# Attention block: layer norm on ScalarE, the second batch projected beside the first group's maxima, value products in two halves

### What does this kernel compute?

```python
# x (4, 512, 256), ctx (4, 1024, 128); 16 heads of 16
xn = layernorm(x)
q, k, v = heads(xn @ Wq + bq), heads(xn @ Wk + bk), heads(xn @ Wv + bv)
y  = softmax(causal(q k^T * scale)) v
qc, kc, vc = heads(xn @ Wcq + bcq), heads(ctx @ Wck + bck), heads(ctx @ Wcv + bcv)
y += softmax(qc kc^T * scale) vc
x += y @ Wp + bp
x += top-2-of-8 expert feed-forward(layernorm(x))
```

### Which lines change?

Four parts. (1) In the front, ScalarE writes the normalised rows as x times the inverse deviation plus a centring term; VectorE only computes the two per-row columns. GpSimd sets the constant rows of the first stacks only after the first norm. (2) The order of the front is new: the second half of batch 0 is projected among the norms, and all 16 projection jobs of batch 1 are set between the maxima of group 0 (5 among the self units, 11 among the cross units), where 5 jobs of batch 0 and 6 of batch 1 stood. (3) The pieces left for the groups fall from 63 to 48, at five places of a group and no longer six. (4) `weigh` moves to the middle of a step for self blocks and the first cross block; for the other 7 cross blocks it is done as two halves of 256 columns, one in the middle of the step and one at its end.

```diff
-    beside = half_of_batch(0, 1)
-    for u in range(SELF_UNITS):
+    beside = half_of_batch(1, 0) + half_of_batch(1, 1)
+    for u in range(2 * SELF_UNITS):
         items.append(("max", u))
-        if u % 3 == 2:
+        if u < SELF_UNITS and u % 3 == 2 or u >= SELF_UNITS and u % 3 != 0:
             items.append(beside.pop(0))
...
-FRONT_OF_1 = [split_job(1, "q", 0), split_job(1, "k", 0), split_job(1, "kc", 0, 0), split_job(1, "qc", 0),
-              split_job(1, "kc", 0, 1), value_job(1, KS)]
...
-FILL_STEPS = (0, 2, 4, 6, 8, 10)
-FILL_I = 1
-_places = [(n, step) for n in range(NG) for step in FILL_STEPS]
+FILL_AT = {2: GH - 1, 4: GH - 1, 6: GH - 1, 8: 0, 10: 0}
+_places = [(n, step) for n in range(NG) for step in FILL_AT]
...
+                if item[0] == "norm":
+                    b = item[1]
+                    act.wait_ge(centre_ready, b + 1)
+                    if b >= 2:
+                        act.wait_ge(front_ready, front_count(("turn", b - 2, CH - 1)))
+                    for j in range(QT):
+                        ins = act.activation(xn[b % 2][:, j, :], x_in[b][:, j, :], ACT.Identity,
+                                             bias=centre[b][:, j:j + 1], scale=rstd[b][:, j:j + 1])
+                    ins.then_inc(xn_ready, 1)
...
-                for j in range(QT):
-                    ins = dve.tensor_scalar(xn[b % 2][:, j, :], x_in[b][:, j, :], mv[:, j, 0:1], rstd[:, j:j + 1],
-                                            ALU.subtract, ALU.mult)
-                ins.then_inc(xn_ready, 1)
...
-            def weigh(n, step, slot):
+            def weigh(n, step, slot, part=None):
 
                 off = step * P if step < KS else 0
-                first = step in (0, KS)
-                last = step in (KS - 1, STEPS - 1)
+                cols = slice(off, T) if part is None else slice(part * T // 2, (part + 1) * T // 2)
+                first = step in (0, KS) and not part
+                last = step in (KS - 1, STEPS - 1) and part != 0
...
-                    if i == FILL_I and (n, step) in FILL_CHUNK:
-                        fill(*FILL_CHUNK[n, step])
-                    if i == GH - 1 and step >= LAG:
-                        weigh(n, step - LAG, slot)
-                    elif i == GH - 1 and prev:
-                        weigh(n - 1, STEPS - LAG + step, 1 - slot)
+                    behind = (step - LAG) % STEPS
+                    whole = behind <= KS
+                    if i % 2 and (step >= LAG or prev) and not (whole and i > 1):
+                        part = None if whole else i // 2
+                        if step >= LAG:
+                            weigh(n, behind, slot, part)
+                        else:
+                            weigh(n - 1, behind, 1 - slot, part)
+                    if (n, step) in FILL_CHUNK and i == FILL_AT[step]:
+                        fill(*FILL_CHUNK[n, step])
```

More of the change, by code:

```diff
@@ L162, in front_items @@
 def front_items():
[L165 to L170, removed]
@@ L171, in front_items @@
-    beside = half_of_batch(0, 1)
-    for u in range(SELF_UNITS):
+    items = [("stats", 0), ("root", 0), ("norm", 0), split_job(0, "kc", 0, 0), split_job(0, "kc", 0, 1), value_job(0, KS),
+             value_job(0, KS + 2), ("turn", 0, 0), ("turn", 0, 1), ("stats", 1), split_job(0, "q", 0), ("root", 1),
+             split_job(0, "k", 0), ("norm", 1), split_job(0, "qc", 0), ("stats", 2), value_job(0, KS + 4), ("root", 2),
+             value_job(0, KS + 6), ("turn", 1, 0), ("turn", 1, 1), ("norm", 2), value_job(0, 0), ("load_self", 0),
+             ("stats", 3), value_job(0, 2), ("root", 3), split_job(0, "kc", 1, 0), split_job(0, "kc", 1, 1),
+             ("turn", 2, 0), ("turn", 2, 1), ("norm", 3), split_job(0, "q", 1), ("load_cross", 0), split_job(0, "k", 1),
+             split_job(0, "qc", 1), ("load_ctx", 2), ("turn", 3, 0), ("turn", 3, 1)]
@@ L187, in front_items @@
-    assert not beside
-    return items
-FRONT_OF_1 = [split_job(1, "q", 0), split_job(1, "k", 0), split_job(1, "kc", 0, 0), split_job(1, "qc", 0),
-              split_job(1, "kc", 0, 1), value_job(1, KS)]
+        if u == 5:
+            items.append(("load_self", 1))
+        if u == SELF_UNITS - 1:
+            items += [("rows", 0, 0), ("load_cross", 1)]
+    return items + beside + [("load_ctx", 3)]
 LN_STEPS = 2 * QT + ROOT_STEPS
@@ L366, in build_attention @@
         mean_var = [sb(f"mean_var_a{i}", [P, QT, 2]) for i in range(2)]
-        rstd = sb("rstd_a", [P, QT])
+        rstd = [sb(f"rstd_a{b}", [P, QT]) for b in range(B)]
+        centre = [sb(f"centre{b}", [P, QT]) for b in range(B)]
         root = sb("root_a", [P, 3, QT])
@@ L406, in build_attention @@
         ln_step, root_ready, xn_ready = sem("ln_step_a"), sem("root_a_ready"), sem("xn_ready")
+        centre_ready = sem("centre_ready")
         front_ready, hi_ready, lo_ready = sem("front_ready"), sem("hi_ready"), sem("lo_ready")
@@ L521, in store_fill @@
                         begun.append(job)
-                        if job == LAST_CTX[1]:
-                            reached_apart(sp, fill_ready, FILL.index(job) + 1, sp_passed)
-                            load_ctx(3)
             pieces = [(e, which) for e in range(E) for which in range(2)]
@@ L529, in _ @@
                     store_fill(n - 1, (10,))
-                store_fill(n, (0,))
                 reached_apart(sp, scores_ready, (n * STEPS + KS) * GH, sp_passed)
@@ L562, in _ @@
             pool.wait_ge(consts, 1)
+            pool.wait_ge(xn_ready, 1)
             stacks[0].set_ones(pool)
@@ L647, in group @@
                 mask_probs(n, 0)
-                split_fill(n, (0,))
                 mask_probs(n, 1)
@@ L705, in group @@
                             copy_rows(0, n + 1)
-                        if i == FILL_I + 1 and (n, step) in FILL_DONE:
+                        if i == 0 and (n, step) in FILL_DONE and FILL_AT[step] == 0:
                             copy_fill(FILL_DONE[n, step])
+                        if i == 0 and (n, step - 1) in FILL_DONE and FILL_AT[step - 1] == GH - 1:
+                            copy_fill(FILL_DONE[n, step - 1])
                     if step == LAG - 1 and prev:
@@ L727, in _ @@
                     act.wait_ge(b_loaded, 16 * N_BIASES)
-                if item[0] == "norm":
+                if item[0] == "root":
                     act.wait_ge(ln_step, item[1] * LN_STEPS + 2 * QT + 1)
                     act.activation(root[:, 1, :], root[:, 0, :], ACT.Sqrt).then_inc(root_ready, 1)
+                if item[0] == "norm":
[7 more added lines that the diff above has]
+                    ins.then_inc(xn_ready, 1)
                 if item[0] == "turn":
@@ L785, in measure, with centre_rows @@
                 root_input(dve, mv[:, :, 1], LN_EPS, root, ln_step, b * LN_STEPS + 2 * QT)
[L787 to L792, removed]
-                for j in range(QT):
-                    ins = dve.tensor_scalar(xn[b % 2][:, j, :], x_in[b][:, j, :], mv[:, j, 0:1], rstd[:, j:j + 1],
-                                            ALU.subtract, ALU.mult)
-                ins.then_inc(xn_ready, 1)
+            def centre_rows(b):
+                inverse_of_root(dve, root, rstd[b][:, :], ln_step, b * LN_STEPS + 2 * QT + 1, root_ready, b + 1)
+                dve.scalar_tensor_tensor(centre[b][:, :], mean_var[b % 2][:, :, 0], -1.0, rstd[b][:, :],
+                                         ALU.mult, ALU.mult).then_inc(centre_ready, 1)
             def split_low(item):
@@ L818, in _ @@
                     measure(item[1])
-                if item[0] == "norm":
-                    norm(item[1])
+                if item[0] == "root":
+                    centre_rows(item[1])
                 if item == FRONT_JOBS[0]:
@@ L990, in weigh @@
                 for h in range(GH):
-                    ins = pe.matmul(ps_sum[h * VW:(h + 1) * VW, off:T], values[slot][:, step, h * VW:(h + 1) * VW],
-                                    probs[step % PROBS][:, h, off:T], start=first, stop=last, tile_position=(0, h * VW))
-                ins.then_inc(summed, 1)
+                    ins = pe.matmul(ps_sum[h * VW:(h + 1) * VW, cols], values[slot][:, step, h * VW:(h + 1) * VW],
+                                    probs[step % PROBS][:, h, cols], start=first, stop=last, tile_position=(0, h * VW))
+                if part != 0:
+                    ins.then_inc(summed, 1)
             def turn_rows(n, kind):
```

### What does the profiler show before the change?

How to read it: one execution, slowest core, us unless ns; L and a number is a source line. 1 busy time by engine, 2 the same in 40 slices (tenths; PEclk the granted TensorE clock), 3 DMA queues, 4 the chain that set the end, 5 groups by cost and what they waited for, 6 DMA issues and landing times. The chain is left out here.

```text
span 1075.3 us, 16713 instructions
## 1 busy us (share of the span) xinstructions
PE 947.9 (88%) x5163; PEld 475.2 (44%) x5164; DVE 610.6 (57%) x1227; ACT 484.6 (45%) x1007; POOL 344.0 (32%) x561
## 2 busy tenths in 40 slices
PE   4678999999999999999999998895737999999994
PEld 2423543333443344433434343324635666666662
DVE  5556678767777867877877776302762323323231
ACT  2111667766666766766766665642210111111110
POOL 7000242532433343334212211204001455454551
PEclk9775899998999999999988987857655999999997
DMA  7385343662554454245335333003300122222221
GB/s 250 112 225 137 100 97 106 184 148 89 135 136 102 143 149 114 72 113 130 86 103 148 76 100 94 2 1 122 137 0 15 35 48 40 48 44 44 44 44 20
DMA packets 65013, 102.00 MB, mean 95 GB/s; under 512 B 12048, under 2 KB 39440, under 8 KB 63920
## 3 DMA queue, kind: packets, MB, share of 16 engines
q1 hardware_dynamic: 55184, 90.09, 30.7%
q0 software_dynamic: 9760, 11.05, 6.2%
HBM read 63.72 MB, written 36.83 MB: 94 GB/s over the span
## 5 line engine op out<-in xcount | busy, mean ns | idle before, releaser
L754 DVE TENSOR_REDUCE neg_max<-ps_max 128x1 f32<-128x512 f32 (+3 forms) x768 | 433.6, 618 | 129.6 <-PE ps_max L866 71.1
L699 ACT ACTIVATE probs<-ps_bank 128x512 f32<-128x512 f32 (+3 forms) x768 | 373.3, 549 | 200.1 <-PE ps_bank L975 126.4
L975 PE MATMUL ps_bank<-q_cross,k_cross 50*128 50x512 f32 x512 | 207.7, 495 | 27.9 <-ACT probs L699 15.4
L866 PE MATMUL ps_max<-k_cross,q_cross 48*128 48x512 f32 x512 | 214.2, 499 | 9.3 <-DVE neg_max L754 6.1
L991 PE MATMUL ps_sum<-probs,values 128*32 128x512 f32 (+3 forms) x1536 | 198.4, 593 | 0.0
L975 PEld LDWEIGHTS ps_bank<-q_cross,k_cross 50*128 50x128 f32 x512 | 89.2, 204 | 182.9 <-ACT probs L699 133.3
L1669 PE MATMUL ps_gate<-w_gate,xT_e 128*128 x312 | 150.3, 605 | 1.1 <-ACT xT_e L1626 1.1
L1629 ACT ACTIVATE gelu<-ps_gate 128x512 f32<-128x512 f32 x39 | 23.3, 597 | 182.0 <-PE ps_gate L1669 182.0
L866 PEld LDWEIGHTS ps_max<-k_cross,q_cross 48*128 48x128 f32 x512 | 90.2, 203 | 31.4 <-DVE neg_max L754 15.7
L1647 DVE TENSOR_SCALAR y_out<-ps_y,slot_weight 128x256 f32<-128x256 f32 x39 | 18.9, 484 | 123.7 <-PE ps_y L1685 123.7
L851 PE MATMUL ps_max<-k_self,q_self 48*128 48x128 f32 (+3 forms) x256 | 83.1, 380 | 5.8 <-DVE neg_max L754 3.2
(11 more groups left out here) (219 smaller groups left out, 1056.2 us busy)
## 6 DMA issues: line engine op xcount, KB each, us to landing
k_cross<-scr_kc SPq DMA_DIRECT2D x96, 128.0 KB, 4.4
scr_kc<-w_gate SPq DMA_DIRECT2D x16, 512.0 KB, 3.1
w_gate<-in_gating_w SPq DMA_DIRECT2D x8, 1024.0 KB, 5.1
scr_v<-w_gate SPq DMA_DIRECT2D x24, 256.0 KB, 3.1
q_self<-scr_q SPq DMA_DIRECT2D x96, 64.0 KB, 2.3
k_self<-scr_k SPq DMA_DIRECT2D x96, 64.0 KB, 2.3
q_cross<-scr_qc SPq DMA_DIRECT2D x96, 64.0 KB, 2.3
values_in<-scr_v SPq DMA_DIRECT2D x16, 384.0 KB, 6.1
```

Source lines behind the costliest of these rows:

```text
L699: act.activation(probs[step % PROBS][:, head_at(step, i), off:T], bank("score", n, step * GH + i)[:, off:T], ACT.Exp, scale=SCALE)\
L754: dve.tensor_reduce(neg_max[kind][:, c, at:at + 1], scores, AX.X, ALU.max, negate=True).then_inc(max_done, 1)
L866: pe.matmul(take_max_bank("unit", n, u, c)[:, :], rounded(q_cross[n % 2][rows, h % LH, t * P:(t + 1) * P]), rounded(k_cross[n % 2][rows, h ...
L975: ins = pe.matmul(out[:, :], rounded(k_cross[slot][rows, h % LH, off:off + P]), rounded(q_cross[slot][rows, h % LH, :]), start=True, stop= ...
```

### What were the times without the change?

| | |
|---|---|
| median of 3 runs | 1065.95 us (1061.19 to 1075.3) |
| profiled execution, its own time | 1077.03 us |
| span of the profile | 1075.3 us |
| PE busy | 947.9 us (88%) |
| DVE busy | 610.6 us (57%) |
| ACT busy | 484.6 us (45%) |
| POOL busy | 344.0 us (32%) |
| mean granted TensorE clock | 0.885 |
| first row of group 0's scores | 109.21 us |

### What did the forecast say?

The prediction took TensorE to bound the groups, and latency and TensorE at half clock the front. From 1066 us it took 13 for the front and 3 for the groups: 1050 us, range 1030 to 1069.

### What happened to the run time?

Change in run time: +6.3%.

The changed kernel takes 1142.16 us (median of 4 runs, 1127.66 to 1148.12) against 1070.62 us before: slower, ratio 1.063 with a 95% interval of 1.049 to 1.078. Ratios leave runs out that were over 1.5% above the fastest of their kernel, and medians keep them.

The account below looks back on a forecast made before the run.

Parts of the forecast that it names:

- 13 us less in the front: Front: the groups begin near 96 us in place of 109, so minus 13 us.
- 3 us less in the groups: Groups: the sum of savings from pieces, cost of halves and more even feeding, taken as minus 3 us.
- the two halves at 10 to 15 us: Groups, value products: halves cost at most 24 us over 16 groups; their starts overlap, so 10 to 15 us.
- The shorter bursts feed ScalarE and VectorE more evenly: Groups: shorter bursts give back some of the halves' cost, above all where no piece stands; no separate size.
- 4 us of earlier start: Front: norms leave VectorE and batch 0's second half fills gaps, so maxima start at about 43 us, not 47.
- 3 us of a wait for the cross keys: Front: cross keys are asked for before the maxima begin, so TensorE's 3.03 us idle for them goes.
- 3 us of a shorter cross stretch: Front, cross maxima: 40 us with six jobs becomes 37 with eleven; about 30 at full clock, 52 at half.
- Fewer pieces: Groups: fifteen pieces fewer, at 1.12 us each, save between 4 and 17 us.
- The clock of the groups: Groups: six pieces cost only 1.6 us net, because the clock falls to 0.87 without them.

### Why was the prediction wrong?

The forecast was 1050 us (1030 to 1069): 13 us less in the front, 3 us less in the groups. The measured time is 1142.2 us.

**The main cause, which was not foreseen.** The changed kernel is 72 us slower because TensorE waits longer, at the change from self to cross steps, for the shift rows (the row maxima that the cross scores need, which TensorE transposes, or turns, and which come back by DMA), and its clock falls to half behind such waits. The new form of the value products brings this about: half of a product that used to stand behind the turn of the rows now stands ahead of it, and in the groups compared TensorE arrives 6.81 us after the turn and no longer 7.66, so the wait grew from 0.45 to 1.55 us there and from 12.2 to 22.2 us in all. Half clock in the groups rose from 93 to 299 us, and their mean granted clock fell from 0.92 to 0.78. Three runs bear it out. With the products, and the places of the pieces that go with them, put back, the kernel took 1059.3 us. With the new form kept, the rows sent earlier and a large load moved behind them, it took 1064.6 us. With the old kernel and only the turn of the rows made later, it took 1150.2 us.

**The failing step: the value products were priced as TensorE time alone.** The forecast took the two halves at 10 to 15 us, less something for more even feeding of the other engines, and took the place of a product in the step to be free. The price of halving was, if anything, high: with the halves at the end of the step the kernel took 1068.2 us, 6 to 9 us above the same kernel with whole products. The place was not free: whole products in the middle of the step took 1109.5 us, 50 us more than at the end, and some 31 us of that went when the rows were sent earlier.

**"The shorter bursts feed ScalarE and VectorE more evenly" came true, and was outweighed.** TensorE's waits for the exponentials of ScalarE fell from 15.4 us before to 1.4 us after; with the rows early and the load moved, at a clock of 0.88, they were 4.0 us, against 16.8 us with the old products (4.7 us of waits for the copies of the sums came in return). But the same move shortens the work between the turn of the rows and their use, and so uncovers the rows' DMA.

**The front: minus 13 us forecast, nothing came.** The terms that the forecast names come to 10 us and not to 13: 4 us of earlier start, 3 us of a wait for the cross keys, 3 us of a shorter cross stretch. The first two came: the maxima began at 41.93 us, near the 43 forecast, and the cross maxima did not wait for their keys. But group 0 began at 109.86 us against 109.21, and over all traces at 105.7 to 112.7 us with the new front and 108.2 to 111.8 us with the old. First, TensorE sat idle for 6.45 us among the self maxima. ScalarE waited there for a store to free its tile, and that store stood in the queue behind the early load of the cross stacks (ScalarE, then the DMA queue of SyncE, of the changed kernel):

```profile
56.22 0.69 ACT L738 ACTIVATE w_gate<-ps_bank,b_qc 128x512 fp32r<-128x512 f32 x1 [8.13 <-DMA scr_k<-w_gate]
```

```profile
40.94 4.78 SPq L132 DMA_DIRECT2D q_cross<-scr_qc  x6
45.76 2.75 SPq L132 DMA_DIRECT2D k_cross<-scr_kc  x6
48.56 0.43 SPq L123 DMA_DIRECT2D values_in<-scr_v  x1
49.11 0.35 SPq L474 DMA_DIRECT2D scr_k<-w_gate  x1
```

Second, the cross maxima took 43 us, from 65 to 108, at a clock of 0.69; the forecast was 37. Third, the new front hands the groups a low clock, which the forecast did not price. The same 31 us, before and then after:

```profile
109.00:140.00 31.00, 30.04 (x202) 15.61 (x202) 22.35 (x44) 21.07 (x46) 10.94 (x20) 0.91 0.29 88
```

```profile
109.00:140.00 31.00, 30.09 (x141) 13.99 (x143) 15.66 (x31) 15.63 (x32) 7.11 (x16) 0.51 0.34 112
```

The kernel with the old products and the new front has 0.51 there too, so this is no part of the loss that the products brought. That the front's own gain was lost in these places is read from the traces; no run changed them.

**Fewer pieces: not contradicted.** Forecast was a saving of 4 to 17 us from fifteen fewer pieces. With the products as before, front and pieces together gain some 10 us (1059.3 against 1069.6), and the front gains nothing. No run changed the pieces alone.

**The clock of the groups was taken as given.** The forecast knew that it was 1.00 in groups with pieces and 0.87 without, and let it change with the number of pieces only. It did not ask which wait stood ahead of each fall, although a row of the old trace shows the wait for the rows at 0.45 us, with no slack left.

**What stays open.** How much half clock a wait brings is not set by its length. The old kernel with the turn made later waited 46.0 us in all and had 192 us of half clock; the changed kernel waited 22.2 us and had 299 us, 112 us of them in one stretch behind a wait of 1.23 us, while TensorE was busy throughout. With whole products in the middle, two groups after waits of 1.71 and 1.44 us showed no half clock, and that kernel was 33 us faster than the changed one although it waited longer (27.0 us). So the halves in the middle add something that no run separates. Nor is it known why the early rows alone, without the moved load, left the kernel at 1100.9 us.

### What carries over to other kernels?

Before moving work within a step, ask what it covers: a block of TensorE work that stands between the start of a DMA trip and its use is worth its length in hidden latency, and moving it ahead of the start exposes it. A wait of one or two microseconds, repeated in every group, can cost several times its length when TensorE's clock falls behind it (here 10 us more of waits, and groups 66.6 us longer); look at the granted clock in the slices behind each wait, not at its mean alone. A small transfer that gates the next stage and flies beside large loads takes far longer than alone (6.0 against 1.9 us here), so its turn has to come early enough for that. And where a wait has no name in the profile, look at what else the code waits for at that place, and when it landed.

### What did the runs show of the hardware that was not expected?

- Short waits go with a half clock. In the changed kernel the groups with pieces, from the second on, lasted 38.0 to 44.7 us from cross start to cross start, each with 3 to 13 us at half clock, after waits of 0.55 to 3.48 us; with the products as before, groups with all five pieces and no half clock lasted 36.9 to 37.7 us. The Trainium skill, "TensorE: Matmul & The Clock Gate", section "A second HAM failure mode: psum-queue depth-cycling", tells of a kernel whose frequent short idles between groups of matmuls make the clock swing between its two levels, while the single matmul at full clock is as fast as ever. The trace agrees as to the swing: a cross score at full clock takes 0.50 us in both kernels, at mean clocks of 0.92 and 0.78. But the waits here come once in a group of some 40 us, which is not frequent.
- TensorE stayed at half clock while it was busy: 111.83 of 112 us at 0.50, from 583 to 695 us of the changed kernel, behind a wait of 1.23 us. Being shown as busy did not bring the full clock back there. The other way round, 321 us passed at full clock in the kernel with early rows and the moved load, in groups with pieces whose waits were at most 0.72 us.
- The same 8 KB by the same queue landed in 1.9 us, or in 6.0 us beside the loads of a group's stacks, and in 2.4 us when sent late enough to miss them (the old kernel with the turn of the rows two steps later). Sent 1.5 us later beside the same loads, it took 4.0 in place of 5.4 us, so that it landed at nearly the same time.
